# Two attention layers with experts: batch 3's second attention by query halves, and its end chain in two parts

**Trace summary.** How to read it: one execution, slowest core, us unless ns; L and a number is a source line. 1 busy time by engine, 2 the same in 40 slices (tenths; PEclk the granted TensorE clock), 3 DMA queues, 4 the chain that set the end, 5 groups by cost and what they waited for, 6 DMA issues and landing times.

```text
span 2619.6 us, 39958 instructions
## 1 busy us (share of the span) xinstructions
PE 2144.8 (82%) x14785; PEld 874.9 (33%) x14789; DVE 1558.0 (59%) x2754; ACT 1272.3 (49%) x2281; POOL 869.7 (33%) x938
## 2 busy tenths in 40 slices
PE   3989999899777788999868778899977687767776
PEld 2434444444312133544312123444422232121122
DVE  3444446456677736555676745655576777786731
ACT  1433333343357853343347864344326465657873
POOL 0656664454410024554511103454443100001203
PEclk9999999999989998999979989999988898899998
DMA  3000010010110010000210000000021100200000
GB/s 82 15 13 24 24 48 13 12 40 25 49 41 17 1 31 13 13 24 29 69 41 21 13 4 28 13 24 29 17 64 39 49 1 17 81 17 3 7 1 8
DMA packets 81200, 69.14 MB, mean 26 GB/s; under 512 B 46672, under 2 KB 62800, under 8 KB 80496
## 3 DMA queue, kind: packets, MB, share of 16 engines
q1 hardware_dynamic: 81008, 66.60, 9.1%
HBM read 57.58 MB, written 8.98 MB: 25 GB/s over the span
## 4 chain that ended last, share of the span: by engine, by line
PE 61%; DVE 21%; ACT 8%; issue 6%; SPq 3%; DMA 1%; POOL 0%; ACTq 0%; POOLq 0%; DVEq 0%
PE banks L898 59%; DVE pmax L2380 5%; ACT ring L1788 3%; DVE part_max L1978 3%; ACT room L1595 1%; SPq L687 1%; ACT p_sum L1788 1%; PE banks L1037 1%; DVE room L2130 1%; DVE h L1948 1%; DVE tmp L1872 1%; DVE stats L1936 1%; DVE room L1872 1%; PE banks L1387 1%; DVE oT L1999 1%
## 5 line engine op out<-in xcount | busy, mean ns | idle before, releaser
L2380 DVE TENSOR_REDUCE pmax<-banks 128x2 f32<-128x1024 f32 x512 | 610.2, 1221 | 191.7 <-PE banks L898 188.2
L898 PE MATMUL banks<-ring,v 128*9 128x512 f32 (+4 forms) x2816 | 557.7, 574 | 0.0
L1978 DVE TENSOR_REDUCE part_max<-banks 128x2 f32<-128x1024 f32 (+3 forms) x384 | 365.4, 957 | 310.0 <-PE banks L898 307.3
L898 PE MATMUL banks<-qT,kT 64*128 64x512 f32 (+4 forms) x2048 | 463.3, 516 | 78.8 <-DVE pmax L2380 36.7
L837 POOL TENSOR_TENSOR p_sum<-p_sum,ring 128x512 f32<-128x512 f32 (+3 forms) x320 | 305.7, 955 | 639.9 <-PE banks L898 417.0
L1788 ACT ACTIVATE ring<-banks 128x512 f32<-128x512 f32 x768 | 416.4, 597 | 127.4 <-PE banks L898 124.7
L1554 ACT ACTIVATE ring<-banks 128x1024 f32<-128x1024 f32 (+3 forms) x320 | 245.5, 767 | 446.4 <-PE banks L898 445.4
L839 POOL TENSOR_TENSOR p_sum<-p_sum,ring 128x512 f32<-128x512 f32 (+3 forms) x320 | 307.8, 962 | 25.1
L898 PE MATMUL banks<-oT 64*128 64x512 bf16 x1024 | 187.4, 401 | 93.3 <-ACT ring L1788 40.3
L870 POOL TENSOR_TENSOR room<-room 128x512 f32<-128x512 f32 x32 | 40.6, 1268 | 662.7 <-ACT room L1595 662.7
L898 PEld LDWEIGHTS banks<-qT,kT 64*128 64x128 f32 (+1 forms) x2048 | 145.3, 167 | 302.0 <-issue 103.4
(11 more groups left out here) (277 smaller groups left out, 2585.2 us busy)
## 6 DMA issues: line engine op xcount, KB each, us to landing
inv_bc<-softmax_inverses SPq DMA_DIRECT2D x64, 256.0 KB, 3.9
w_qk<-in_L_attn_w_qkv SPq DMA_DIRECT2D x64, 64.0 KB, 2.0
low<-in_L_ffn_attention_mask SPq DMA_DIRECT2D x4, 1024.0 KB, 5.8
stage<-rope_constants SPq DMA_DIRECT2D x4, 1024.0 KB, 4.9
x_b<-in_L_attn_x SPq DMA_DIRECT2D x4, 512.0 KB, 4.7
w_v<-in_L_attn_w_qkv SPq DMA_DIRECT2D x32, 64.0 KB, 2.0
stage<-in_L_ffn_w SPq DMA_DIRECT2D x8, 256.0 KB, 6.1
out<-x_b SPq DMA_DIRECT2D x16, 128.0 KB, 1.8
```

The lines of the kernel that those rows point to most:

```text
L898: return pe.matmul(dst, lhsT, rhs, start=start, stop=stop)
L1978: dve.reduce_max(part_max[:, :, t, c], banks[MAX_PAIR[m]][:, :, 0:w], AX).then_inc(sem("row_max"), 1)
L2380: dve.reduce_max(pmax1[:, :, g, t, c], banks[(0, 3)[USE1["max", m, b] % 2]][:, :, :], AX).then_inc(sem("row_max1"), 1)
```

**Old kernel.**

| | us |
|---|---|
| median of three runs | 2623.24 |
| lowest and highest run | 2619.49, 2625.3 |
| span of the profiled execution | 2619.6 |
| PE, DVE, ACT, POOL busy in it | 2144.8, 1558.0, 1272.3, 869.7 |
| batch 3's second attention, first exponential to the last matmul | 2306.8 to 2540.4 |
| end chain | 2540.4 to 2619.6 |

**Task.**

```python
h = _layernorm(x) * (1 + ca) + sa
x = x + ga * _L1_attn_ref(h, ...)
h = _layernorm(x) * (1 + cb) + sb
x = x + gb * _L1_ffn_ref(h, ...)
```

**Patch.** In batch 3 alone a unit is now group u % 4 and half u // 4 (`unit1`), so the first four units finish the contexts of the first 512 tokens. Where `u // C` and `u % C` picked the stacks and the columns, `unit1(b, u)` does. PE waits for a group's loads at each first-half unit; before, at every second unit.

The end chain is made in two halves of four token tiles (`last_half(c)`). The first stands in steps 84 to 126 of batch 3's second attention; batch 2's steps, which took steps 1 to 90, now take 1 to 80. `mod1` for both halves is in the first. The second half is what remains behind the attention. There the eight expert matmuls of tiles 4 to 7 go to eight different banks (`END_BANKS`) without waiting for each other, ACT scales tiles 4 and 6, and DVE makes tiles 5 and 7 whole (`END_ON_DVE`). POOL adds tiles 4 and 6 one at a time (`end_tile`). The fillers between the expert steps and behind `~best` and `~coef` go.

```diff
+def unit1(b, u):
+    if b == B - 1:
+        c, g = divmod(u, NG)
+        return g, c
+    return divmod(u, C)
...
+def last_half(c):
+    return (["mod1"] * (c == 0) + [f"ctxT{c}", f"wo1_{c}", f"~lnd_{c}", f"lnd{c}", f"lg{c}", f"~lg{c}", f"~best1_{c}", f"~best2_{c}", f"~coef{c}"]
+            + [f"ex{n}" for n in range(T * c, T * (c + 1))])
+END_BANKS = (5, 2, 3, 0, 1, 4, 6, 7)
+END_ON_DVE = (5, 7)
...
     if b == B:
-        return [(s, B - 1) for s in ADD1 + MOE]
+        return [(s, B - 1) for s in last_half(1)]
     if b == B - 1:
-        return [(s, b) for s in VALUES1] + [(s, b - 1) for s in ADD1 + MOE]
+        return [(s, b) for s in VALUES1] + [(s, b - 1) for s in ADD1 + MOE] + [(s, b) for s in last_half(0)]
...
-        return {-1: steps[:1], 0: steps[1:2], **spread(steps[2:], 1, 90)}
+        half = len(steps) - len(last_half(0))
+        return {-1: steps[:1], 0: steps[1:2], **spread(steps[2:half], 1, 80), **spread(steps[half:], 84, 126)}
...
+                if step[0][:2] == "ex" and b is None:
+                    self.at = bank[END_BANKS[int(step[0][2:]) - T]]
...
+            def end_tile(t):
+                k = (t - 4) // 2
+                pool.wait_ge(sem("end_out"), k + 1)
...
+                pool.tensor_tensor(x[:, t, :], x[:, t, :], moe[:, t, :], ALU.add).then_inc(sem("end_pool"), 1)
...
+                if c:
+                    read_out(pe, ("lg1", m))
+                for n in range(T * c, T * (c + 1)):
+                    t, a = divmod(n, 2)
+                    if c:
+                        side.of((f"ex{n}", m))
+                    else:
+                        side_free((f"ex{n}", m))
+                    mm(side[:, :], hT[:, t * P:(t + 1) * P], experts[:, 4 * a:4 * a + 4, :].rearrange("p e d -> p (e d)")).then_inc(sem("side_mm"), 1)
...
-                if m == 0 or m % (2 * US) == 0:
-                    pe.wait_ge(sem(f"stacks{u // 2}"), 16 * LOADS1 * (b + 1))
+                if m % US == 0 and half1 == 0:
+                    pe.wait_ge(sem(f"stacks{group}"), 16 * LOADS1 * (b + 1))
...
-                    for _ in range(3 if filler else 0):
+                    for _ in range(3 if filler and s[:2] != "ex" and s[:3] != "~be" and s[:3] != "~co" else 0):
...
+                    if c and t in END_ON_DVE:
+                        filled(dve, (f"ex{n}", m))
+                        for e in range(4 * a, 4 * a + 4):
+                            src = side[:, (e % 4) * D:(e % 4 + 1) * D]
+                            if e == 0:
+                                link(dve.tensor_scalar(moe[:, t, :], src, coef[:, t, 0:1], bias_tok[:, t:t + 1], ALU.mult, ALU.add))
+                            else:
+                                link(dve.scalar_tensor_tensor(moe[:, t, :], src, coef[:, t, e:e + 1], moe[:, t, :], ALU.mult, ALU.add))
+                        if a:
+                            link(tt(moe[:, t, :], moe[:, t, :], mod1[:, 1, :], ALU.mult))
+                            tt(x[:, t, :], x[:, t, :], moe[:, t, :], ALU.add).then_inc(sem("end_dve"), 1)
```

More of the change, by code:

```diff
@@ L489, in of @@
                 b = LATE_IN.get(step)
-                self.at = bank[5] if b is None else banks[(0, 3)[USE1["side", step, b] % 2]][:, 0, :]
+                if step[0][:2] == "ex" and b is None:
+                    self.at = bank[END_BANKS[int(step[0][2:]) - T]]
+                else:
+                    self.at = bank[5] if b is None else banks[(0, 3)[USE1["side", step, b] % 2]][:, 0, :]
             def __getitem__(self, key):
@@ L625, in moe_side, with last_side @@
                 yield MOE[-1]
+            def last_side(c):
+                for s in last_half(c):
+                    yield s
+                for r in range(2 * c, 2 * c + 2):
+                    if c:
+                        sp.wait_ge(sem("end_pool"), r - 1)
+                        sp.wait_ge(sem("end_dve"), r - 1)
+                    else:
+                        sp.wait_ge(sem("x_final"), T // 2 * (B - 1) + r + 1)
+                    sp.dma_start(out[B - 1, 2 * r * P:2 * (r + 1) * P, :].rearrange("(k p) d -> p k d", p=P), xs3[(B - 1) % 3][:, 2 * r:2 * r + 2, :]).then_inc(sem("stored"), 16)
             def mod_side(b):
@@ L892, in _ @@
             experts_out(B - 2)
-            experts_out(B - 1)
+            experts_out(B - 1, range(4))
+            for t in range(4, T):
+                if t not in END_ON_DVE:
+                    end_tile(t)
         @block.tensor
@@ L1337, in max1_item @@
                     rows = slice(par * HM, par * HM + K_ALL)
-                    last = mm(dst[:, par, :], qs[u // C][rows, g, t * P:(t + 1) * P], ks[u // C][rows, g, c * HALF:(c + 1) * HALF])
+                    last = mm(dst[:, par, :], qs[group][rows, g, t * P:(t + 1) * P], ks[group][rows, g, c * HALF:(c + 1) * HALF])
                 last.then_inc(sem("s1_mm"), 1)
@@ L1598, in moe_side, with last_side @@
                 yield "~moe"
+            def last_side(c, hT):
+                m = B - 1
+                if c == 0:
+                    yield "mod1"
+                filled(act, (f"ctxT{c}", m))
+                copy(ctxT[:, c * HALF:(c + 1) * HALF], side[:, :]).then_inc(sem("side_out"), 1)
+                yield f"ctxT{c}"
+                yield f"wo1_{c}"
+                yield f"~lnd_{c}"
+                turned((f"lnd{c}", m), hT, 1, m, c, 3, 4)
+                yield f"lnd{c}"
+                yield f"lg{c}"
+                four = slice(4 * c, 4 * c + 4)
+                act.wait_ge(sem("lg_sub"), m + c + 1)
+                act.activation(lg[:, four, :], lg[:, four, :], ACT.Exp).then_inc(sem("lg_exp"), 1)
+                for s in (f"~lg{c}", f"~best1_{c}", f"~best2_{c}", f"~coef{c}"):
+                    yield s
+                act.wait_ge(sem("coef"), 2 * (m + c + 1))
+                if c:
+                    act.wait_ge(sem("moe"), T * m + 4)
+                for n in range(T * c, T * (c + 1)):
+                    t, a = divmod(n, 2)
+                    if c == 0 or t not in END_ON_DVE:
+                        filled(act, (f"ex{n}", m))
+                        for e in range(4 * a, 4 * a + 4):
+                            bias = bias_tok[:, t:t + 1] if e == 0 else 0.0
+                            ins = act.activation(prod[:, t % 4, e, :], side[:, (e % 4) * D:(e % 4 + 1) * D], ACT.Identity, bias=bias, scale=coef[:, t, e:e + 1])
+                        if c == 0:
+                            ins.then_inc(sem("side_out"), 1)
+                        elif a:
+                            ins.then_inc(sem("end_out"), 1)
+                    yield f"ex{n}"
             def mod_side(b, hT):
@@ L2362, in late_chain @@
             def late_chain(b):
+                if b == B:
+                    yield from last_side(1)
+                    return
                 if b == B - 1:
```

206 lines of the change are left out of this document (146 added, 60 removed).

**After the run.** Run time went down by 0.72%.

The changed kernel takes **2601.72 us** (median of 4 runs, 2598.21 to 2604.56). The kernel before took 2621.36 beside it (4 runs, 2618.47 to 2625.3). The ratio is 0.9928, with a 95% interval of 0.9909 to 0.9947. So the change is faster by 0.7%. The prediction was 2603 in a range of 2593 to 2613, and faster with a chance of 0.88.

A forecast was written before the change was run, and what follows sets the result against it. The end chain, 79.2 us with nothing beside it, was taken as what to shorten, with DVE limiting the steps that take work in. 45 us off and 16 + 9 = 25 on make 20: 2603 us, range 2593 to 2613.

The forecast's parts named there:

- The end chain: Behind batch 3's last attention: 79.2 us become 21.2 + 12.0 = 33.2; 45 us taken off.
- Fillers and pairs: End chain: six fillers and eight pairs of expert matmuls need 1.4 + 9.0 = 10.4 us from the router's read-out.
- The half chain in the steps: Half chain moved into steps 84 to 97: costs 16 us, between bounds of 11 and 22.
- some 20 us longer than 27: Sign that the forecast is right: steps 84 to 103 this much longer, waits ended by row maxima on DVE.
- Eight expert steps: Eight expert matmuls with four scalings each, in steps 100 to 122: 1.1 us each, 9 us on.
- Batch 2's chain, denser: Batch 2's chain pressed from steps 1 to 90 into 1 to 80: same work, costs nothing.
- The order by query halves: Batch 3's units want stack groups 1 to 3 at earlier maxima: costs nothing, 13 us of cover less the landing.
- mod1 did not wait for POOL: mod1 at step 84 waits for POOL's last tile of batch 2: costs nothing, 3 or 4 steps of cover.
- (a): The steps hide more: 15 us on, 30 off, 2593 us; chance 0.08.
- (b): The steps pay the upper bounds: 22 + 18 = 40 us on, 5 off, 2618 us; chance 0.08.
- (c): The eight end matmuls find PE at its lower clock: 4.7 us, 2608 us; chance 0.08.
- (d): Stalls from step 84 drop PE to 1.2 GHz until step 127: 66 us on, 45 off, 2644 us; chance 0.04.

The follow-up runs named there:

- experiment 3: Changed kernel with the column operations of the first half chain (step 91) run three times instead of once, writing the same values: 2609.62 us, ratio 0.9953.
- Experiment 5: Kernel of experiment 4 with batch 2's chain spread over steps 1 to 90 again, mod1 and context transpose at steps 96 and 99: 2586.68 us, ratio 0.9869.
- experiment 4: Changed kernel with most of the half chain moved behind the last row maximum, to steps 103 to 113, expert matmuls to 119 to 126: 2593.33 us, ratio 0.9891.
- experiment 6: Changed kernel without the fillers of the end chain (matmuls on unused data that keep PE busy): 2606.63 us, ratio 0.9938.
- experiment 1: Kernel before with only batch 3's order of units changed, query half outside and group inside: 2623.15 us, ratio 1.0007.
- experiment 7: Changed kernel with one added wait on POOL, so its end-chain tiles 4 and 6 wait for DVE's tiles 5 and 7: 2605.51 us in one run.

**Why the prediction was right, step by step.**

**The end chain: 45 off.** Measured 45.3, and the parts hold as well, within 1 us. To the first scaling 22.1 us for a predicted 21.2; behind it 11.8 for 12.0. The 0.9 too little is nearly all the router: from its first matmul to the read-out (2582.72 to 2584.47) it takes 1.75, and I had put 1.0 by halving. The timeline shows 1.71 for 8 matmuls, where before 16 took 1.95. Inside the second part two sizes were off and cancelled. Fillers and pairs: predicted 1.4 + 9.0 = 10.4 us from the read-out, measured 2584.47 to 2595.4, 10.9; but the six fillers took 2.72, 0.45 each, not 0.23, and the sixteen matmuls 8.58. And DVE's tiles 5 and 7 were to take "some 6 us": they run from 2591.20 to 2599.58, 8.4, as an operation from a bank takes 0.38 and not 0.3, and the additions are held up by POOL (below). POOL still ends 0.9 us later, so it cost nothing.

**The half chain in the steps: 16.** Steps 84 to 103 grew by 18.1 us. They lost one expert step of batch 2 (1.2) and pay for one of the first half's eight (0.8, below), so the half chain costs 18.1 + 1.2 - 0.8 = 18.5. It lies between the bounds 11 and 22 as forecast, 2.5 us above the 16. The reason holds: experiment 3 shows DVE's time paid one to one there, with the waits ended by row maxima. But DVE is busy only 38.51 - 26.11 = 12.4 us longer in these steps, so its busy time is not the whole of the 18.1. The sign "some 20 us longer than 27" had counted attention alone: the stretch took 31.8 before, and 49.9 is 2.9 above the 47 meant. The Trainium skill's page "Perfetto Trace Analysis" (Optimizing Scalar/DVE Operations) says that grouping into larger operations can improve throughput on a saturated engine; by it the half, with nearly as many operations, would have cost about the whole's 22 (an estimate). It agrees in part, since the twelve column operations take 2.4 us for four columns as for eight; but the tile-sized operations do halve, statistics from 1.64 to 0.87 and normalised tiles from 2.14 to 1.12.

**Eight expert steps: 9.** Steps 104 to 126 grew by 5.6 us. Their rows, before and with the change:

```profile
2507.10:2538.20 31.10, 22.83 (x165) 5.72 (x166) 1.89 (x9) 27.39 (x50) 0.00 (x0) 1.00 0.00 1
2529.90:2566.60 36.70, 29.19 (x178) 7.18 (x180) 1.81 (x9) 35.05 (x78) 11.97 (x15) 1.00 0.01 4
```

ACT has 28 operations more, seven times the four scalings of an expert step: the one that PE makes in step 103 is scaled behind the exponentials of step 104. So seven lie here, at 0.8 us each, for the 1.1 I took between 0.5 and 2.3, and eight make 6.4. ACT has 35.05 us of work in 36.7, so it is the bound and its idle 0.36 of the earlier trace rows is filled.

**Batch 2's chain, denser: "same work", costed at nothing.** This step was wrong in size. Steps 0 to 83 are 3.4 us longer, of which 1.2 is an expert step that came in from behind step 84; 2.2 remain. Experiment 5 undoes it and gets all of it back. One place can be named: step 73, where row maxima are handed over, takes 4.86 us for 3.19. An expert matmul (2462.85) now stands right behind the hand-over, and POOL's additions for an earlier tile stand beside it. Before, and with the change:

```profile
2453.23 0.17 DVE L2392 CAST nmax_hl<-nmax 128x8 bf16<-128x8 f32 x1
```

```profile
2458.62 0.79 DVE L2575 CAST nmax_hl<-nmax 128x8 bf16<-128x8 f32 x1
...
2459.46 0.74 POOL L925 TENSOR_TENSOR room<-room 128x256 f32<-128x256 f32 x1
...
2459.72 0.51 DVE L2575 CAST nmax_hl<-nmax 128x8 bf16<-128x8 f32 x1
```

DVE's two small copies of the new row take 0.79 and 0.51 us for 0.17 each, and end 0.03 us behind an addition on POOL (the last section); PE's wait for a row maximum there is 1.73 us for 0.24. How the step's 1.67 us divide between the two was not tried apart. Before the change the same happened at the hand-over of step 89 (0.85 and 0.51 us), where it no longer does. So about 1 us has moved from the stretch behind step 84 into this one, and the half chain's 18.5 may be that much too low. In experiments 4 and 6 steps 0 to 83, with the same instructions as in the change, took 174.4 us, 2.5 more, at a granted clock of 0.95 for 1.00 in steps 48 to 63 and 0.82 for 0.85 in 16 to 31; why it was lower stays open. So the term is 2 to 5 us.

The sum of the terms is 18.5 + 6.4 + 2.2 = 27.1 for a predicted 25, against 45.3 for 45. That the 25 came so near is partly luck: the half chain was 2.5 us dearer and batch 2's chain 2.2, and the experts were 2.6 cheaper. The two spans differ by 45.3 - 27.2 - 1.2 = 16.9 us, the last term being the start of step 0; the medians differ by 19.6, for a predicted 20.

**What cost nothing.** The order by query halves did (experiment 1). mod1 did not wait for POOL: its 0.22 us were PE's. These two stand as predicted.

**The rivals.** (a), the steps that hide more, did not come with this change, but it is what experiment 4 does: 14.3 on, for its 15, and 2593.33, for its 2593. The room that the prediction saw behind step 104 was there; the change put 18.5 + 0.8 of its 24.9 us ahead of it. (b) would have been 40 on; it was 27.2. (c), PE at its lower clock at the end: the clock was indeed lower, so the reason given against it, fillers at 0.23 us, failed; but it did not decide. POOL ended 16.0 us behind the read-out, for 16.4 in the forecast and 20.0 in (c). The granted clock is 0.50 in the fillers and 0.53 in the first pairs, then 1.00:

```profile
2584.20:2586.80 2.60, 2.60 (x9) 1.13 (x9) 1.76 (x10) 0.23 (x1) 0.00 (x0) 0.50 0.00 0
2586.80:2590.10 3.30, 3.30 (x6) 1.38 (x5) 2.78 (x17) 0.00 (x0) 0.00 (x0) 0.53 0.00 0
2590.10:2595.40 5.30, 5.28 (x13) 2.06 (x11) 4.52 (x15) 4.41 (x16) 2.03 (x3) 1.00 0.00 0
```

At 0.50 to 0.53 TensorE runs at 1.2 GHz, at 1.00 at 2.4. The level rose about 2590.1, PE having worked through from 2584.28, fillers and pairs. So the last pair was done at 2595.4 and tile 6's, two pairs earlier, at 2593.7, ahead of POOL's 2596.84. The Trainium skill's page "TensorE: Matmul & The Clock Gate" (Part 1) says that activity releases the higher clock; these rows agree. Without fillers it went the same way (experiment 6: 0.51, and 1.00 from 2593.7). (d), a low clock from step 84 on: the granted clock did fall there, to 0.80 in steps 92 to 103, but it was 1.00 again from step 107. How much of the 18.5 us is the clock's share and how much the wait on DVE was not separated: in experiment 4 both vanish together.

**What to carry to other kernels.**

When work is moved under a loop, its price depends on which steps take it in: the same half chain with its experts cost 25 us when it began beside row maxima that keep DVE busy 14.63 of 16.2 us, and 10 to 11 when most of it stood behind them, where DVE is idle, and with wider spacing. So read the busy shares step by step before choosing the place, and put the operations behind the last step that needs the engine they use. At an end with nothing beside it, count the rounds through one buffer: seven waits of 1.28 us went when every round got a bank of its own.

**What was not expected of the hardware.**

A VectorE operation with two tensors in SBUF does not run beside an addition on POOL; it waits until that one ends. In the change `x_b<-x_b,w_row` starts on DVE at 2594.68 and ends at 2595.44. POOL's addition runs from 2594.56 to 2595.29, so DVE ends 0.15 us behind it. At 2599.08 the same: DVE ends at 2599.58 and POOL's addition (from 2598.98, 0.45 us) at 2599.43, 0.15 before. In experiment 7 DVE's 0.36 us end at 2597.12, 0.14 behind POOL's, and alone it takes 0.29. POOL's own lengths are the same in all of these, 1.26, 0.72 and 0.45. Where VectorE starts first, POOL is the one that waits: in the change, far ahead of this stretch, an operation of 128x512 on POOL that starts at 422.79, 0.17 us behind one on DVE (422.62, 1.17 us), takes 2.13 for 1.27. The 15 such operations of 128x512 in the change's trace that start beside a running operation of POOL all end 0.54 to 0.55 us behind it; alone they take 0.69. The copies of 128x8 to bf16 at step 73 are held too, though they read one tile. DVE's operations that read a bank and one tile in SBUF are not held: seven take 2.67 us for tile 5 in experiment 7, with POOL idle, and for tile 7, with POOL at work. The Trainium skill's page "SBUF — State Buffer" (SBUF: two separate sides) describes it as a port pair which VectorE and GpSimd take in turns for a whole instruction, also for a VectorE operation with two inputs in SBUF; the rows agree. At the end it cost nothing, as POOL ended last; at step 73 it made a hand-over longer that PE waits for.
